# A transformer layer on eight cores: projections in another order, a third weight buffer in attention, and a last stage that works four output tiles at a time

## The edit

The key buffers `kr` go from two to four. In the first stage TensorE projects three K parts before the first norm products, takes the V projections of group 0 between the K projections of group 1, and has another order of transposes and projections in each later group; the odd V projections of the last group use the banks `kA` and `kB`. ScalarE's copies follow that order. In attention `wfb` goes from two buffers to three, the FFN slots are one instead of two in some steps, and a new weight tile is begun only 10 steps after the third last one ended. The sums over the ternary weights (`c_row`) move from behind attention into its last 50 steps. In the last stage the product goes into four banks, the first block advances all four together as GELU values arrive, the sums of squares use two banks in turn, and the gates of one tile are interleaved with the next. ScalarE begins five GELU tiles of the next block ahead of the first block's statistics, and has its gates in that interleaved order.

```diff
+    kr += [sbA(f"kr{i}", [128, 1024], BF16) for i in (2, 3)]
...
-    wfb = [sbB(f"wfb{i}", [128, D]) for i in range(2)]
+    wfb = [sbB(f"wfb{i}", [128, D]) for i in range(3)]
...
-            more = 2
+            more = 2 if n % 16 < 8 or n % 8 in (0, 3, 6) else 1
...
+    CROW_AT = {NSTEP - 50 + 8 * i: i for i in range(4)}
...
+        if not todo and len(ends) >= 3 and G < ends[-3] + 10:
             continue
...
+    def v_banks(g, sub):
+        return (kA, kB) if g == NG - 1 and sub % 2 else (v0[:], v1[:])
+
     cA, cB = pb[0], pb[1]
     fps = [pb[2], pb[3]]
-    cps = [psS[0][:, 0:512], psS[0][:, 512:1024]]
-    stp, sqp = pb[0], pb[1][:, 0:512]
+
+    ops = [pb[2][:], pb[3][:], psS[0][:, 0:512], psS[0][:, 512:1024]]
+
+    sqp = [pb[0][:, 0:256], pb[1][:, 0:256]]
+    stp = [pb[0][:, 256:260], pb[1][:, 256:260]]
...
         load_w(1)
+        load_w(2)
...
-            if n + 2 < 64:
-                load_w(n + 2)
+            if n + 3 < 64:
+                load_w(n + 3)
...
-            if v:
+            if g == NG - 1:
+                e.wait_ge(s_vev, 2 * (v - 1) if sub else 2 * v)
+            elif v:
                 e.wait_ge(s_vev, 2 * v)
...
-        for p in range(4):
-            project_k(0, p)
-            if p == 1:
-                e.wait_ge(q_c0, 16 * 3)
-            if p:
-                norms(KU(0, p - 1), p - 1, ku)
+        project_k(0, 0)
+        project_k(0, 1)
+        project_k(0, 2)
+        e.wait_ge(q_c0, 16 * 3)
+        norms(KU(0, 0), 0, ku)
+        project_k(0, 3)
+        norms(KU(0, 1), 1, ku)
         for sub in range(4):
             transpose_x(1, sub)
+        norms(KU(0, 2), 2, ku)
         norms(KU(0, 3), 3, ku)
...
-        for sub in range(4):
-            project_v(0, sub)
+            project_v(0, p)
...
             project_k(g, 1)
+            project_v(g, 1)
             transpose_x(g + 1, 0)
-            project_v(g, 1)
             e.wait_ge(s_uk, 2 * g)
             norms(KU(g, 0), 0, ku)
+            project_k(g, 2)
             transpose_x(g + 1, 1)
-            project_k(g, 2)
             norms(KU(g, 1), 1, ku)
+            project_v(g, 2)
             transpose_x(g + 1, 2)
-            project_v(g, 2)
+            project_k(g, 3)
             transpose_x(g + 1, 3)
-            project_k(g, 3)
             norms(KU(g, 2), 2, ku)
...
-        for p in range(4):
-            project_k(g, p)
-            if p == 1:
-                e.wait_ge(s_uk, 2 * g)
-            norms(*((KU(g, p - 1), p - 1, ku) if p else (KU(g - 1, 3), 3, ku)))
+        project_k(g, 0)
+        norms(KU(g - 1, 3), 3, ku)
+        project_k(g, 1)
+        project_k(g, 2)
+        e.wait_ge(s_uk, 2 * g)
+        norms(KU(g, 0), 0, ku)
+        project_k(g, 3)
+        norms(KU(g, 1), 1, ku)
         project_q(3, 0)
+        norms(KU(g, 2), 2, ku)
+        project_q(3, 1)
         norms(KU(g, 3), 3, ku)
-        project_q(3, 1)
...
+            if G == 1:
+                e.wait_ge(s_vev, 8 * NG)
...
+        def c_row(i):
+            if i == 0:
+                e.wait_ge(s_tern, 64)
+            e.wait_ge(s_zc, NB)
+            if i >= 2:
+                e.wait_ge(s_cc, i - 1)
+            a = (acc1, acc0)[i // 2]
+            e.matmul(fps[i % 2][:], ones_f[:], a[:, 512 * (i % 2):512 * (i % 2) + 512],
+                     start=True, stop=True).then_inc(s_cp, 1)
...
+            if G in CROW_AT:
+                c_row(CROW_AT[G])
 
         e.wait_ge(s_ex, NSTEP)
-        prep_over(e)
-        for i, a in enumerate((acc1, acc1, acc0, acc0)):
-            if i >= 2:
-                e.wait_ge(s_cc, i - 1)
-            e.matmul(cps[i % 2], ones_f[:], a[:, 512 * (i % 2):512 * (i % 2) + 512],
-                     start=True, stop=True).then_inc(s_cp, 1)
...
-        def ffn_out(k):
+        def ffn_out(k, groups):
             tc, half = divmod(k, 2)
             b = tc // 2
+            if groups[0] == 0:
+                if k == 0:
+                    e.wait_ge(q_w2, 16 * 8)
+                if k < 2:
+                    e.wait_ge(s_cc, k + 3)
+                if k >= 4:
+                    e.wait_ge(s_t, 2 * (k - 4) + 1)
+            for i in groups:
+                if k % 4 == 0:
+                    e.wait_ge(s_gelu, 8 * b + i + 1)
+                for hc in range(4 * i, 4 * i + 4):
+                    c = hc * 256 + (tc % 2) * 128
+                    mm = e.matmul(ops[k % 4], hT[b % 2][:, c:c + 128],
+                                  wpp[:, hc * D + half * 512:hc * D + (half + 1) * 512],
+                                  start=(hc == 0), stop=(hc == HCN - 1))
+            if groups[-1] == 7:
+                mm.then_inc(s_pj, 1)
+
+        def sum_squares(k):
+            b, i = divmod(k, 8)
+            e.wait_ge(s_hsq, k + 1)
             if k == 0:
-                e.wait_ge(q_w2, 16 * 8)
-                e.wait_ge(s_zc, 4 * HCN)
-            if k >= 2:
-                e.wait_ge(s_t, 2 * k - 3)
-            for hc in range(HCN):
-                if k % 4 == 0 and hc % 4 == 0:
-                    if k == 0 and hc:
-                        sum_squares(hc // 4 - 1)
-                    e.wait_ge(s_gelu, 8 * b + hc // 4 + 1)
-                c = hc * 256 + (tc % 2) * 128
-                mm = e.matmul(fps[half][:], hT[b % 2][:, c:c + 128],
-                              wpp[:, hc * D + half * 512:hc * D + (half + 1) * 512],
-                              start=(hc == 0), stop=(hc == HCN - 1))
-            mm.then_inc(s_pj, 1)
-
-        def sum_squares(k):
-            i = k % 8
-            e.wait_ge(s_hsq, k + 1)
-            if i == 0 and k:
-                e.wait_ge(s_hr, 2 * (k // 8))
-            e.matmul(sqp, ones_b[:], hsq[k % 2][:, 0:512], start=(i == 0), stop=False)
-            e.matmul(sqp, ones_b[:], hsq[k % 2][:, 512:1024], start=False, stop=(i == 7)).then_inc(s_hqa, 1)
+                e.wait_ge(s_ue, 32)
+            elif i == 0 and b >= 2:
+                e.wait_ge(s_sd, 4 * (b - 1))
+            for j in range(4):
+                mm = e.matmul(sqp[b % 2], ones_b[:], hsq[k % 2][:, 256 * j:256 * (j + 1)],
+                              start=(i == 0 and j == 0), stop=(i == 7 and j == 3))
+            mm.then_inc(s_hqa, 1)
...
-        for b in range(8):
-            for i in range(4):
-                ffn_out(4 * b + i)
-                if b == 0 and i == 0:
-                    sum_squares(7)
-                if i == 0:
-                    stats(b)
-                if 4 * b + i >= 2:
-                    out_proj(4 * b + i)
-                if b + 1 < 8:
-                    sum_squares(8 * b + 8 + 2 * i)
-                    sum_squares(8 * b + 9 + 2 * i)
+        for i in range(8):
+            for k in range(4):
+                ffn_out(k, [i])
+            if i == 6:
+                stats(0)
+            for k in ([0], [1], [2, 3], [4, 5], [6, 7], [8], [9, 10], [11, 12, 13])[i]:
+                sum_squares(k)
+        ffn_out(4, list(range(8)))
+        sum_squares(14)
+        sum_squares(15)
+        out_proj(2)
+        ffn_out(5, list(range(8)))
+        out_proj(3)
+        stats(1)
+        out_proj(4)
+        sum_squares(16)
+        sum_squares(17)
+        ffn_out(6, list(range(8)))
+        out_proj(5)
+        for k in (18, 19, 20):
+            sum_squares(k)
+        ffn_out(7, list(range(8)))
+        out_proj(6)
+        for k in (21, 22, 23):
+            sum_squares(k)
+        for k in range(8, 32):
+            b, i = divmod(k, 4)
+            ffn_out(k, list(range(8)))
+            out_proj(k - 1)
+            if i == 0:
+                stats(b)
+            if b + 1 < 8:
+                sum_squares(8 * b + 8 + 2 * i)
+                sum_squares(8 * b + 9 + 2 * i)
+        out_proj(31)
...
-            if n >= 2:
-                e.wait_ge(q_ko[n % 2], 16 * (n // 2))
-            rotate(KU(g, p), p, g + g // 4, kr[n % 2][:].rearrange("p (k t) -> p k t", k=2))
+            if n >= 4:
+                e.wait_ge(q_ko[n % 4], 16 * (n // 4))
...
-            if G == G0[1]:
+            if G == 26:
                 proj_over(e)
...
+            if G - 1 in CROW_AT:
+                c_copy(CROW_AT[G - 1])
         unit_copy(31)
         for i in range(14):
             unit_end(31, i)
 
-        for i, d in enumerate((acc1, acc1, acc0, acc0)):
-            e.wait_ge(s_cp, i + 1)
-            e.tensor_copy(out=d[:, 512 * (i % 2):512 * (i % 2) + 512], in_=cps[i % 2]).then_inc(s_cc, 1)
...
-            if more:
-                add_h(8 * b + 10)
-                add_h(8 * b + 11)
+
             gate_in(4 * b)
-            gate_out(4 * b)
-            if more:
-                add_h(8 * b + 12)
-                add_h(8 * b + 13)
-            gate_in(4 * b + 1)
-            gate_out(4 * b + 1)
-            if more:
-                add_h(8 * b + 14)
-                add_h(8 * b + 15)
-            gate_in(4 * b + 2)
-            gate_out(4 * b + 2)
-            gate_in(4 * b + 3)
-            gate_out(4 * b + 3)
```

(97 more changed lines are left out.)

## The computation

```python
xn = _layernorm(x)                      # x: 2 x 8192 x 1024
Q = xn @ Wq + bq; K = xn @ Wk + bk; V = xn @ Wv + bv
Q, K = _rope_pair(Q, K)                 # 16 heads of 64
scores = jnp.einsum('bhqd,bhkd->bhqk', Q, K)
attn = softmax(where(causal, -inf, scores) / sqrt(64))
s = (attn @ V) @ Wo + bo
h = gelu(xn @ absmean(W_fc).T)          # ternary weights, 4096 hidden
h = layernorm(h, ln_w, ln_b)
g = silu(h @ absmean(W_proj).T)
return x + s * g
```

## Where the time went without the edit

| | us |
|---|---|
| median of 3 runs | 2186.19 (2183.66 to 2289.87) |
| the profiled execution's own time | 2178.87 |
| its span (slowest core) | 2177.3 |
| TensorE (PE) busy | 1979.4 (91%) |
| ScalarE (ACT) busy | 1592.5 (73%) |
| VectorE (DVE) busy | 1281.7 (59%) |
| exponentials of attention, 1088 on ACT | 1112.4 busy, 58.0 idle ahead of them |

### Profiler output for the unedited kernel

The page is one execution under the profiler, slowest core; times in us unless marked ns, Lnnn a source line. Parts: engine busy times, 40 slices in busy tenths (PEclk is TensorE's granted clock), DMA queues, the critical chain, the costliest instruction groups (busy, mean ns, idle before and its releaser), DMA issues.

```text
span 2177.3 us, 43761 instructions; the slowest of 8 cores (2164.6 to 2177.3 us)
## 1 busy us (share of the span) xinstructions
PE 1979.4 (91%) x14220; PEld 1008.0 (46%) x14220; DVE 1281.7 (59%) x2291; ACT 1592.5 (73%) x1796; POOL 167.4 (8%) x265
## 2 busy tenths in 40 slices
PE   4699999999986999999999899899999887899998
PEld 2244444444433455555545555455554333444443
DVE  4456565656544656756666576566563524677675
ACT  2154554554627999999999899898999997555551
POOL 2000110110100000000000000000000000111110
PEclk9899999999998999999999999999999999999999
DMA  9577796895744152442522514424327502544441
GB/s 223 130 242 236 231 295 193 251 285 186 235 145 151 64 180 69 127 136 84 171 69 88 179 60 137 151 79 130 123 74 184 180 1 72 170 148 162 156 145 58
DMA packets 122630, 326.76 MB, mean 150 GB/s; under 512 B 10928, under 2 KB 47920, under 8 KB 118832
## 3 DMA queue, kind: packets, MB, share of 16 engines
q1 hardware_dynamic: 84352, 202.32, 30.0%
q0 software_dynamic: 38064, 121.65, 18.8%
HBM read 235.84 MB, written 96.47 MB: 153 GB/s over the span
## 4 chain that ended last, share of the span: by engine, by line
PE 55%; DVE 14%; ACT 13%; issue 9%; DMA 8%; DVEq 1%; ACTq 0%; POOL 0%; SPq 0%; POOLq 0%
ACT Pb L994 9%; PE pb L617 9%; PE psS L721 8%; PE psS L582 7%; PE pb L747 6%; PE pb L750 6%; PE pb L766 6%; DMA wfb<-WpT 3%; DMA wfb<-WfT 2%; DMA K_dram<-kr 2%; PE pb L775 2%; PE pb L839 2%; ACT hT L1004 1%; PE psS L566 1%; PE pb L751 1%
## 5 line engine op out<-in xcount | busy, mean ns | idle before, releaser
L994 ACT ACTIVATE Pb<-psS,bias 128x1024 bf16<-128x1024 f32 x1088 | 1112.4, 1141 | 58.0 <-PE psS L723 43.4
L721 PE MATMUL psS<-Q_sb,Ksb 64*128 64x512 bf16 (+3 forms) x1280 | 411.9, 346 | 58.4 <-ACT Pb L994 43.4
L723 PE MATMUL psS<-Q_sb,Ksb 64*128 64x512 bf16 (+3 forms) x1280 | 419.4, 352 | 0.0
L747 PE MATMUL pb<-Pb,Vsb 64*128 64x512 bf16 (+3 forms) x1280 | 333.9, 346 | 11.5 <-DVE ey L1228 10.7
L748 PE MATMUL pb<-Pb,Vsb 64*128 64x512 bf16 (+3 forms) x1280 | 335.5, 349 | 0.0
L750 PE MATMUL pb<-Pb,Vsb 64*128 64x512 bf16 (+3 forms) x1280 | 331.5, 346 | 3.7 <-DVE Pb L1284 2.4
L751 PE MATMUL pb<-Pb,Vsb 64*128 64x512 bf16 (+3 forms) x1280 | 333.7, 349 | 0.0
L766 PE MATMUL pb<-xn,wfc 64*128 64x512 bf16 x1024 | 305.1, 381 | 31.2 <-DVE zst L1258 31.2
L775 PE MATMUL pb<-xn,wfc 64*128 64x512 bf16 x1024 | 305.5, 382 | 0.0
L1284 DVE TENSOR_TENSOR Pb<-Pb,masks 128x512 bf16<-128x512 bf16 (+1 forms) x320 | 117.2, 367 | 233.2 <-ACT Pb L994 232.5
L721 PEld LDWEIGHTS psS<-Q_sb,Ksb 64*128 64x128 bf16 x1280 | 110.5, 93 | 307.5 <-issue 280.7
(11 more groups left out here) (127 smaller groups left out, 2667.6 us busy)
## 6 DMA issues: line engine op xcount, KB each, us to landing
xt<-x_kv SPq DMA_DIRECT2D x64, 512.0 KB, 9.2
z_dram<-zst SPq DMA_DIRECT2D x128, 256.0 KB, 3.4
zb<-z_dram POOLq DMA_DIRECT2D x64, 512.0 KB, 5.1
V_dram<-Vst SPq DMA_DIRECT2D x16, 1536.0 KB, 15.3
Vsb<-V_dram SPq DMA_DIRECT2D x32, 768.0 KB, 7.8
tab<-tabk SPq DMA_DIRECT2D x16, 1024.0 KB, 8.0
K_dram<-kr SPq DMA_DIRECT2D x64, 256.0 KB, 5.8
gt<-WfT POOLq DMA_DIRECT2D x32, 512.0 KB, 8.1
```

The source lines that it names most:

```text
L721: e.matmul(b[:, o:o + w], Ksb[0:64, 128 * kc:128 * (kc + 1)], Q_sb[0:64, qc + 128 * a:qc + 512], start=True, stop=True)
L723: mm = e.matmul(b[:, 512 + o:512 + o + w], Ksb[64:128, 128 * kc:128 * (kc + 1)], Q_sb[64:128, qc + 128 * a:qc + 512], start=True, stop=Tru ...
L747: e.matmul(oA, wA[0:64], pA[0:64], start=first, stop=last)
L994: e.activation(out=Pb[G % 5][:], in_=psS[G % 2][:], func=AF.Exp, scale=0.125, bias=bias8[:, q:q + 1]).then_inc(s_ex, 1)
```

## Timing with the edit

New time over old: 0.977, so faster.

The changed kernel takes 2133.8 us against 2185.05 us by the medians of all runs. One of the four runs of the kernel before was disturbed (2289.87 us), so the ratio is taken from the undisturbed ones: 0.977, with a 95% interval of 0.975 to 0.979, or some 50 us less.

A forecast was written before the change was run, and what follows sets the result against it. Three stages with three limits: TensorE short of work at the start, ScalarE's exponentials in attention, TensorE almost full behind it. Gains of 18 + 4 + 28 + 10 = 60 us take 2185 to 2125 us, range 2098 to 2156.

The forecast's parts named there:

- 28 of ScalarE's 43.4 us of waiting: Attention: third weight buffer and fewer slots a step cut exponentials' idle time waiting for scores; 28 of 43.4 us won.
- the fewer slots: Attention: fewer FFN slots a step spread TensorE's surplus over steps that had room; within the 28 us, no separate size.
- Four buffers take most of that wait away: Start of projections: VectorE's 32.1 us wait for key stores mostly goes with four key buffers; 18 us won.
- what the prediction called little, the order: Projections behind the start: TensorE is kept nearly full, so their new order can win little.
- the 4 forecast: End of projections: the last V projections, now with two pairs of banks, should give 4 us.
- 10 us won from the sums over the weights and the first outputs: Behind attention: 8.9 us wait for weight sums, their matmuls and GELU pacing mostly go; TensorE almost full, so 10 us.
- The feared slower end: Projections: new order makes TensorE wait 6 us more in each of 13 groups, adding 78 us: 2203 us; slower: chance 0.02.

## Afterwards

### Why the prediction was right, and where its terms were wrong

The predicted time was 2125 us with a range of 2098 to 2156, and 2133.8 us was measured. The main cause of the gain is the third weight buffer: put alone into the kernel before, it took 2138.0 us against 2185, the same ratio (0.977) as the whole change. With only two buffers in the changed kernel it took 2168.8 us. Beside the third buffer the rest of the change nets to about nothing, because the projections, in their new order, won 30 us and the last stage lost 30.

**Attention: the mechanism was right, the size too small.** The prediction said that VectorE's waits for weight tiles made it copy the FFN bank late, that TensorE waited for the bank, and ScalarE for TensorE's scores. One such stall in the trace of the kernel before shows all three. VectorE waited for a tile,

```profile
1057.30 0.75 DVE L1195 TENSOR_SCALAR ta<-wfb,thr 128x1024 bf16<-128x1024 f32 x1 [4.00 <-DMA wfb<-WpT]
...
1061.22 0.69 DVE L1258 COPY zst<-pb 128x512 f32<-128x512 f32 x1
```

TensorE waited for the copy that stood behind it in VectorE's order,

```profile
1062.05 0.37 PE L766 MATMUL pb<-xn,wfc 64*128 64x512 bf16 x1 [3.24 <-DVE zst L1258]
```

and ScalarE for the next scores:

```profile
1063.22 1.11 ACT L994 ACTIVATE Pb<-psS,bias 128x1024 bf16<-128x1024 f32 x1 [3.33 <-PE psS L723]
```

With two buffers the load of this tile could be asked for only when the tile two before it was done, at 1050.3 us. The tile between them kept VectorE for 2.3 us, the awaited one came in at 1057.3. With a third buffer it is asked for one tile earlier. The Trainium skill (Trainium Kernel Development and Optimization, Best Practices) has "Double-buffer for performance"; here two buffers were not enough: they left 70 us of VectorE's waits, and three left 15. The prediction took 28 of ScalarE's 43.4 us of waiting as won; 37 went, to 6.4 us, and the exponentials' busy time fell by 9.1 more because gapless ones overlap. Attention gave 47.0 us. The prediction also gave the fewer slots a part. With two slots a step put back, the changed kernel took 2136.2 us, so beside three buffers they had none that can be measured. With two buffers, attention took 1152.0 us against 1166.5 in the kernel before, so something in the rest of the change wins 14.5 us when weight tiles come late; which part of it does that, the slots or the later start of a tile, stays open.

**Projections: the sum was nearly right, the cause wrong.** The step that failed is the 18 us put on "Four buffers take most of that wait away". The wait did go, but it was a wait of VectorE (32.1 us), and the prediction took it as time of TensorE. With four key buffers as its only change, the kernel before took 2182.1 us: some 5 us less in total, and nothing visible in this stage (649.6 us against 650.0). With two key buffers the changed kernel took 2135.6 us, 1.8 more. So what the prediction called little, the order, must have given most of the 30 us. No run tested it alone; the traces show where the time went, 28.6 us on the two profiled cores: 9.3 at the start (7.4 of them still there with two key buffers, where group 2 began at 116.7 us against 124.1), because V projections of group 0 now stand between the K projections of group 1, instead of one behind the other. K and V parts go to different banks, so each hides the other's wait for ScalarE's copy; before, these were three waits of 1.31 us between the V projections and two of 1.56 and 1.13 us between the K ones. In groups 2 to 14 it was 16.7 us, because the transposes no longer stand ahead of the V projection that can hide their wait for VectorE (11.1 us of waits, and 6.1 of matmuls slowed behind them). The last group gave 2.6, against the 4 forecast.

**Last stage: the wrong sign.** The prediction had 10 us won from the sums over the weights and the first outputs. That start of the stage did win, and more than 10, but the prediction put the new order of the later blocks at nothing, and a block there became 6.1 us longer. What it left out is VectorE's order against TensorE's. TensorE's output projection of a block's last tile moved one tile later, right ahead of the statistics of the next block. VectorE's fold, which reduces the sums for these statistics, stayed behind the gate that needs that projection. So TensorE waits some 4.8 us in each of seven blocks (33.5 in all), and in the block looked at it ran at half clock for 3.4 us after the wait; the stage took 384.9 us instead of 355.2. With the fold moved ahead of that gate, and nothing else, it took 345.0 and the kernel 2094.97 us.

That is 10 us better than before, the size the prediction had, but not for its reason alone. In that run the start of the stage, up to the third block's statistics, was 17.6 us shorter than before, and the next five blocks were still 6.2 us longer in all; the one looked at took 41.0 us against 39.9, with 1.9 us of waits for ScalarE's squares in it. So the start had been priced too low, and the blocks behind it have a cost of their own even with the fold in its place.

**The feared slower end did not come.** New waits in each of 13 groups of projections were the case for 2203 us. In those groups TensorE is now idle for 0.8 us in all.

By stage the forecast was 22, 28 and 10 us of gain, and the profiled executions show 30.2, 47.0 and a loss of 29.7. The first two errors were 27 us one way and the third 40 the other; that the total missed by only 9 us owes much to their cancelling.

### What to carry to other kernels

An engine that works in order for several others (here VectorE: weights for TensorE, and bank copies that free TensorE) needs its loads so early that it never waits, since its wait becomes everybody's; count the buffers by the time from the release of one to the landing of the next, against the time the engine takes for a tile. When a piece of work is moved later on one engine, look at what the consumer engine has queued behind the instruction that needs it, and whether the first engine waits for any of that. A wait of a busy engine is worth its full length only if it reaches the engine that sets the end: follow it there before pricing it.

### What the runs showed of the hardware that was not expected

A wait of 4.7 us on TensorE cost more than its length: the granted clock was 0.50 in the 3.4 us behind it and 0.83 in the 8.6 that followed. In a block of 46.0 us TensorE was busy for 41.2, and for 39.2 in the same block of 41.0 us with the fold moved, so the wait had some 2 us of slower matmuls behind it. Over the whole last stage the same 1614 matmuls took 335.9 us, at a mean granted clock of 0.93, against 318.6 us at 0.98 with the fold moved. Of the 39.6 us between the two stages on these cores, 17.3 were slower matmuls and 22.3 idle time.

The exponentials' busy time depends on how they are fed. The mean of one was 1141 to 1143 ns in both kernels, yet nine in a row took 9.15 us from the start of the first to the end of the last. With the last at its full 1.14 us, that is a start every 1.00 us: the record of one begins before that of the one ahead has ended. By this estimate a gap costs its own length and about 0.14 us more.
